# Attention and output projection on 64x64 tiles over three PSUM pairs, with the second normalise on VectorE and a new order, in an 8-core attention + mixture-of-experts kernel

## The chip, the cores and the metric

The kernel runs on the 8 cores of one Trainium2 chip. Each core has a matrix engine (PE), a vector engine (DVE), a scalar engine (ACT), GpSimd (POOL) and a queue engine for transfers (SP). The cores share nothing here: each computes 12 of the 96 columns of the input and loads all weights. The time is the device time of the slowest core in microseconds (us), the median of several executions.

## The reference

x is (1, 64, 96, 64). A column-wise attention (8 heads of 32 channels over the 64 rows of a column) with a gate is added to it, then a mixture of 8 experts of which each token takes two. Cut to what is computed:

```python
xn = _ln_c(x)                                  # mean and variance over the 64 channels
z = (xn - mean) * rsqrt(var + 1e-5) * gamma + beta
q, k, v = z @ Wq, z @ Wk, z @ Wv               # 8 heads of 32
gate = sigmoid(z @ Wg + bg)
a = softmax(q k^T / sqrt(32) + 1e9 * (mask - 1))   # over the 64 rows of one column
x = x + (gate * (a v)) @ Wo + bo
t = _ln_t(x)                                   # second layer norm, no gamma
logits = t @ ffn_Wg + ffn_bg                   # 8 experts, top 2, softmax over the two
for e in range(8):
    h = gelu(t @ W1[e] + b1[e], approximate=False)      # 64 -> 256
    out = out + w_dense[:, e] * (h @ W2[e] + b2[e])     # 256 -> 64
x = x + out
```

All of it is in float32.

## The kernel before

A core holds its 12 columns as 6 tiles (p = 0 to 5) of two columns x 64 rows = 128 partitions; two tiles make a group (g = 0 to 2) of 256 tokens. Nothing is scheduled by a planner: every engine runs a list of calls written out by hand at the end of its block, and semaphores tie the lists together.

Products go to eight PSUM banks. Six of them are three pairs, taken in turns: the table `TURNS` (line 63) lists (what, index, pair), and `take_turn` (L709) makes PE wait until the reader of the turn before on the same pair has read it. Banks 6 and 7 lie outside the turns: bank 6 holds first the weights A of the keys, then attend's and out_project's outputs of all tiles (`att_ps`, `oproj_ps`), and both take the sums y of `combine` by the table `Y_BANKS`.

The stages, by their names in the code:

- Start: SP asks for x of group 0, the constants, the mask and then `wgvo` (weights of gate, values and output), ACT for the rest of x and then `wqk` in two halves. SP asks for the mask once the rest of x has landed. `warm_up` (L701) multiplies zeros. `key_weights` (L706) forms A = Wk Wq^T of each head, in two halves on 128x64 tiles, each evacuated by ACT.
- Per group: layer norm on DVE and POOL (`first_norm_stats`, `first_mean_variance`, `first_rstd`, `first_normalised`), `x_transpose` (L725), `z_evac` (ACT), `fill_keys` (L738), `fill_values` (L752), `fill_gate` (L763) and their evacuations (`key_evac` L319 and L459, `val_evac` L325, `gate_tanh` L332).
- Per tile: `scores` (L774), `add_bias` (DVE, L478), `maximum` (DVE, L482), `subtract_max` (POOL, L267), `exps` (ACT, L338), `sums` and `inverse` (DVE, L486, L490), `normalise` (POOL, L272), `prob_transpose` (PE, L784), `probT_evac` (ACT, L343), `attend` (PE, L799: eight products of 128x64 tiles, where half of the value weights are zeros), `apply_gate` (DVE, L496), `out_project` (PE, L809: four products of 128x64), `residual` (DVE, L503), statistics of the second norm on DVE (L507, L511).
- Per group: `second_rstd` and `second_normalised` (POOL, L247 to L254), `x2_transpose` (L818), `z2_evac` (DVE, L517), `logits` (L830), `read_logits`, `choose`, `choice_tanh` and `choice_weights` (top two of eight and their weights), `weights_transpose` (L871) and `out_bias` (L883).
- Per unit u = 0 to 11 (four per group, two experts each): `hidden` (L843), `gelu` (ACT, L353, two per unit), `combine` (L862), `accumulate` (DVE, L574 to L584: a sum into x_all for the first expert, into second_sum for the second), and per group `add_out_bias` (L590), `add_sums` (L595) and the store on SP (L222).

One matrix product in float32 is two PE instructions in the trace, so counts of the trace are twice those of the order of instructions.

## Time and profile before

| | |
|---|---|
| Median of 3 runs | 63.16 us (62.83 to 63.55) |
| Profiled execution | 63.65 us |
| Span of its slowest core (core 4) | 61.8 us |
| Spans of the eight cores | 60.1 to 61.8 us |
| PE busy | 52.6 us (85%), 1266 instructions |
| PE weight load busy | 40.9 us (66%) |
| DVE busy | 39.9 us (65%), 169 instructions |
| ACT busy | 39.3 us (64%), 91 instructions |
| POOL busy | 24.6 us (40%), 39 instructions |
| Granted PE clock, mean of core 4 | 0.997 |

The profile is taken by the hardware on each core; times in it count from the start of the core's span. The engines overlap, so their busy times don't add up to the span. Rows of the timeline give the start, how long it took, the engine and line, and in brackets the idle time before and who ended it; a matmul's end is modelled, and consecutive blocks overlap by the depth of PE's pipeline. So the cost of a block of matmuls is read from its start to the start of the next.

### The profile page before, as it was taken

To read this page: it belongs to the slowest core of one execution; us is meant where nothing else is said; L and a number is where in the kernel's file an instruction comes from. 1 tells how busy PE (TensorE), PEld (TensorE's weight loads), DVE (VectorE), ACT (ScalarE), POOL (GpSimd) and SP (SyncE) were. 2 spreads that over 40 slices of the span, in tenths; PEclk is the share of its full clock that TensorE was granted. 3 is DMA by queue.
4 is the path that set the end of the run, shared out by engine and by line. 5 is a ranking of instruction groups with operands and counts; after the bars stand their busy time and mean duration, and the time that the engine had idled before them with its cause. 6 is when DMAs were issued, how large, how long until landed. Compare 5 with 4: busy or idle time off the path is not lost.

```text
span 61.8 us, 2985 instructions; the slowest of 8 cores (60.1 to 61.8 us)
## 1 busy us (share of the span) xinstructions
PE 52.6 (85%) x1266; PEld 40.9 (66%) x1266; DVE 39.9 (65%) x169; ACT 39.3 (64%) x91; POOL 24.6 (40%) x39
## 2 busy tenths in 40 slices
PE   3998986969387997778799999999999999999800
PEld 2552364557146786667688978878898988799800
DVE  2994526799999394788750599504889149519660
ACT  0622429786943999799089847599922899794000
POOL 5728706066689875789739000000840000000000
PEclk9999999999999999999999999999999999999998
DMA  0679503796510000000000000000001000010001
GB/s 0 180 140 251 116 27 58 260 300 210 192 11 0 11 0 5 11 0 0 0 16 0 11 0 11 0 0 11 0 0 53 0 0 11 0 42 5 11 0 42
DMA packets 2261, 3.06 MB, mean 50 GB/s; under 512 B 840, under 2 KB 1864, under 8 KB 2120
## 3 DMA queue, kind: packets, MB, share of 16 engines
q1 hardware_dynamic: 1816, 2.42, 15.0%
q10 hardware_dynamic: 432, 0.46, 3.0%
q8 instruction: 10, 0.16, 1.1%
q14 instruction: 3, 0.02, 0.1%
HBM read 2.68 MB, written 0.20 MB: 47 GB/s over the span
## 4 chain that ended last, share of the span: by engine, by line
PE 65%; DMA 12%; ACT 9%; DVE 5%; issue 4%; SPq 1%; DVEq 0%
PE ps L862 19%; PE ps L843 17%; DMA wgvo_in<-in_wgvo 7%; PE ps L799 6%; DMA x_all<-in_x 5%; PE ps L774 5%; PE ps L784 5%; ACT keys L319 3%; PE ps L738 3%; ACT prob L338 3%; PE ps L818 2%; ACT probT L343 2%; PE ps L752 2%; PE ps L809 2%; PE ps L763 2%
## 5 line engine op out<-in xcount | busy, mean ns | idle before, releaser
L353 ACT ACTIVATE hid<-ps,const 128x256 f32<-128x256 f32 x48 | 18.1, 501 | 3.5 <-PE ps L843 3.5
L862 PE MATMUL ps<-w_sb,hid 128*64 128x64 f32 x384 | 12.7, 223 | 0.1
L862 PEld LDWEIGHTS ps<-w_sb,hid 128*64 128x64 f32 x384 | 11.9, 138 | 0.4 <-issue 0.2
L843 PE MATMUL ps<-z,w_sb 64*64 64x256 f32 x192 | 11.9, 380 | 0.0
L843 PEld LDWEIGHTS ps<-z,w_sb 64*64 64x64 f32 x192 | 7.7, 133 | 1.4 <-ACT hid L353 0.2
L574 DVE SCALAR_TENSOR_TENSOR x_all<-ps,wexp,x_all 128x64 f32<-128x64 f32 x24 | 5.7, 279 | 2.8 <-PE ps L862 2.6
L272 POOL TENSOR_TENSOR prob<-prob,row_inv 128x512 f32<-128x512 f32 x6 | 6.3, 1043 | 2.8 <-DVE row_inv L490 2.8
L267 POOL TENSOR_TENSOR score<-score,row_max 128x512 f32<-128x512 f32 x6 | 6.2, 1043 | 2.6 <-DVE row_max L482 2.6
L774 PE MATMUL ps<-keys,z_both 64*64 64x256 f32 x48 | 4.5, 394 | 2.7 <-ACT keys L319 1.5
L799 PE MATMUL ps<-probT,vals 128*64 128x64 f32 x96 | 4.6, 229 | 1.2 <-ACT probT L343 0.8
L343 ACT ACTIVATE probT<-ps 128x512 f32<-128x512 f32 x6 | 3.6, 605 | 3.0 <-PE ps L784 2.9
L496 DVE SCALAR_TENSOR_TENSOR gated<-gate_t,ps 128x256 f32<-128x256 f32 x6 | 2.5, 422 | 4.5 <-PE ps L799 4.5
L799 PEld LDWEIGHTS ps<-probT,vals 128*64 128x64 f32 x96 | 3.7, 137 | 2.3 <-issue 1.1
L701 PE MATMUL ps<-warm 128*64 128x256 f32 x10 | 4.3, 593 | 1.0 <-DVE warm L597 1.0
L478 DVE TENSOR_TENSOR score<-ps,mask_bias 128x512 f32<-128x512 f32 x6 | 4.1, 682 | 1.1 <-PE ps L774 0.9
L247 POOL TENSOR_SCALAR var_eps<-meanvar 128x2 f32<-128x2 f32 x3 | 0.7, 233 | 10.2 <-DVE meanvar L511 10.0
L774 PEld LDWEIGHTS ps<-keys,z_both 64*64 64x64 f32 x48 | 1.7, 131 | 4.4 <-ACT keys L319 2.8
L319 ACT ACTIVATE keys<-ps 128x512 f32<-128x512 f32 x5 | 2.9, 594 | 2.2 <-PE ps L738 2.2
L584 DVE SCALAR_TENSOR_TENSOR second_sum<-ps,wexp,second_sum 128x64 f32<-128x64 f32 x18 | 4.2, 275 | 0.0
L784 PE MATMUL ps<-ident,prob 64*64 64x64 f32 x192 | 4.1, 223 | 0.0
L486 DVE TENSOR_REDUCE row_sum<-prob 128x8 f32<-128x512 f32 x6 | 4.1, 678 | 0.0
L482 DVE TENSOR_REDUCE row_max<-score 128x8 f32<-128x512 f32 x6 | 4.0, 673 | 0.1
(75 smaller groups left out, 85.8 us busy)
## 6 DMA issues: line engine op xcount, KB each, us to landing
w_sb<-in_w SPq DMA_DIRECT2D x1, 1024.0 KB, 7.6
w_sb<-in_w SPq DMA_DIRECT2D x1, 512.0 KB, 10.0
wqk_in<-in_wqk ACTq DMA_DIRECT2D x2, 160.0 KB, 3.6
wgvo_in<-in_wgvo SPq DMA_DIRECT2D x1, 320.0 KB, 4.6
mask_bias<-in_mask SPq DMA_DIRECT2D x1, 192.0 KB, 2.5
out<-x_all SPq DMA_DIRECT2D x3, 64.0 KB, 1.5
x_all<-in_x ACTq DMA_DIRECT2D x1, 128.0 KB, 3.1
x_all<-in_x SPq DMA_DIRECT2D x1, 64.0 KB, 2.6
```

Of the source, the lines that this page charges most:

```text
L267: g_.tensor_tensor(sc, sc, over_keys(row_max[:, p, :]), ALU.subtract).then_inc(sub_done, 1)
L272: g_.tensor_tensor(pr, pr, over_keys(row_inv[:, p, :]), ALU.mult).then_inc(prob_ready, 1)
L319: a_.activation(keys[:, g, i:HB:2, :], src, ACT.Copy).then_inc(key_read[g][i], 1)
L343: a_.activation(dst, pair_of(PROB_T, p)[:, :, 0:GT], ACT.Copy).then_inc(probT_read, 1)
L353: last = a_.activation(hid[:, m, e, :], pair_of(HIDDEN, u)[:, e, GT * f:GT * f + GT], ACT.Gelu, bias=col(K_B1 + 2 * (m % BP) + e))
L574: last = v_.scalar_tensor_tensor(x_all[:, k, :], y[:, k % GP, 0, :], wexp[:, k, 2 * pair:2 * pair + 1], x_all[:, k, :], ALU.mult, ALU.add)
L701: t_.matmul(ps[0:C, 2, 0:2 * P], warm[:, :], warm[:, :].unsqueeze(1).broadcast_to([P, 2 * P // C, C]), start=True, stop=True)
L774: last = t_.matmul(dst[half(ip), b, 0:GT], z_both[half(b), g, tok], keys[half(b), g, :, tok], start=True, stop=True)
L784: last = t_.matmul(dst[half(q), i, S * r:S * r + S], prob[half(i), p, c:c + S], ident[half(i), half(i)], start=True, stop=True)
L799: last = t_.matmul(att_ps[r:r + 2 * CH, b // 2, S * ip:S * ip + S], vals[:, p // GP, ip, HB * (p % GP) + b, :], probT[:, p, ip, b, :], sta ...
L843: last = t_.matmul(dst[half(b), e, GT * f:GT * f + GT], w1_sb[half(e), c:c + C], z2[half(e), g, :], start=True, stop=True)
L862: last = t_.matmul(ps[half(i), Y_BANKS[u], c:c + C], hid[:, 2 * u + f, e, tok], w2_sb[:, 2 * (2 * (u % EP) + f) + e, :], start=(f == 0), s ...
```

## The change

The edit has these parts:

1. `attend` multiplies on 64x64 tiles: 16 products per tile with the contraction cut in two halves of 64 partitions, the halves to the two banks of the pair. `vals` is laid out anew (128 partitions, 24 x 32 zeros between the heads, zeroed by POOL alone), and `val_evac` reads a bank over 128 partitions instead of 64 partitions over both banks.
2. `out_project` multiplies on 64x64 tiles: 8 products, the two halves of the contraction to two banks; `residual` adds them one after the other (L505, L507), the second waiting for the first.
3. Both take turns on the three pairs (ATT and O_PROJ in `TURNS`) instead of sharing bank 6. The banks 6 and 7 are then `combine`'s alone, in turns from the start. `combine` stays on 128x64 tiles.
4. `key_weights` forms A from 32-row tiles (8 products of 64 columns per half), in four banks with one evacuation for both halves. `warm_up` is a product of 64x128 on a 64x64 tile, in groups of 6, 2, 3 and 2 instead of 4 and 1.
5. `second_normalised` goes from POOL to DVE (L520). `first_variance` of group 0 goes from POOL to DVE (L447).
6. The rest of x is asked for by SP, third, and no longer by ACT ahead of `wqk`.
7. `add_sums` comes ahead of a group's last `accumulate`, which then adds both experts' sums into x_all.
8. The order of calls is new on PE, ACT, DVE and POOL.

The diff, cut to its core (of the table of turns two lines stand):

```diff
-    (X_T, 0, 0), (KEY, 0, 1), (X_T, 1, 2), (VAL, 0, 0), (SCORE, 0, 1), (KEY, 1, 2), (SCORE, 1, 1), (X_T, 2, 0),
...
+    (X_T, 0, 0), (KEY, 0, 1), (GATE, 0, 2), (X_T, 1, 0), (SCORE, 0, 1), (KEY, 1, 0), (SCORE, 1, 2), (GATE, 1, 1),
...
+    (PROB_T, 5, 0), (ATT, 4, 2), (O_PROJ, 3, 1), (X2_T, 0, 0), (ATT, 5, 2), (O_PROJ, 4, 1), (HIDDEN, 0, 0),
...
-Y_BANKS = (7, 7, 7, 6, 7, 6, 7, 6, 7, 6, 7, 6)
-AO_BANK = 6
+Y_BANKS = (7, 6, 7, 6, 7, 6, 7, 6, 7, 6, 7, 6)
...
+            sp.dma_start(x_all[:, GP:TILES, :], x[:, GP:TILES, :]).then_inc(x_rest_loaded, 16)
             sp.wait_ge(x_rest_loaded, 16)
...
-            act.dma_start(x_all[:, GP:TILES, :], x[:, GP:TILES, :]).then_inc(x_rest_loaded, 16)
...
-            def key_weights(b):
-                act.wait_ge(a_done, b + 1)
-                a_.activation(key_columns(b), A_BANKS[b], ACT.Copy, scale=score_scale).then_inc(wkey_ready, 1)
+            def key_weights():
+                act.wait_ge(a_done, 2)
+                a_.activation(wkey[:, :].rearrange("p (r c) -> p r c", r=HB), a_banks, ACT.Copy, scale=score_scale).then_inc(wkey_ready, 1)
...
-                v_.tensor_tensor(x_all[:, p, :], x_all[:, p, :], oproj_ps, ALU.add).then_inc(res_done, 1)
+                src = pair_of(O_PROJ, p)
+                v_.tensor_tensor(x_all[:, p, :], x_all[:, p, :], src[:, 0, 0:C], ALU.add).then_inc(half_res, 1)
+                dve.wait_ge(half_res, p + 1)
+                v_.tensor_tensor(x_all[:, p, :], x_all[:, p, :], src[:, 1, 0:C], ALU.add).then_inc(res_done, 1)
...
+                if pair == EP - 1:
+                    dve.wait_ge(sums_added, g + 1)
...
                 pe.wait_ge(wqk_loaded[b], 16)
                 for copy in range(2):
-                    last = t_.matmul(ps[C * copy:C * copy + C, 6 + b, 0:HB * C], wqk_in[:, b, 0:C], wqk_in[:, b, C:], start=True, stop=True)
+                    for r in range(HB):
+                        rows = slice(CH * r, CH * r + CH)
+                        last = t_.matmul(a_banks[half(copy), r, half(b)], wqk_in[rows, b, 0:C], wqk_in[rows, b, C + C * r:2 * C + C * r],
+                                         start=True, stop=True, tile_position=(CH * r, C * copy))
...
             def attend(p):
+                g, k = divmod(p, GP)
+                dst = take_turn(ATT, p)
...
-                if p >= 1:
-                    pe.wait_ge(res_done, p)
                 for ip in range(2):
-                    for b in range(HB):
-                        r = 2 * CH * (b % 2)
-                        last = t_.matmul(att_ps[r:r + 2 * CH, b // 2, S * ip:S * ip + S], vals[:, p // GP, ip, HB * (p % GP) + b, :],
-                                         probT[:, p, ip, b, :], start=True, stop=True)
+                    for h in range(2):
+                        for j in range(2):
+                            for q in range(2):
+                                last = t_.matmul(dst[half(j), q, S * ip:S * ip + S], vals[half(q), g, ip, k, j, CH * h:CH * h + 2 * CH],
+                                                 probT[half(q), p, ip, 2 * j + h, :], start=(h == 0), stop=(h == 1))
...
             def out_project(p):
+                dst = take_turn(O_PROJ, p)
...
                 for f in range(2):
                     for i in range(2):
-                        last = t_.matmul(oproj_ps[half(i), :], gated[:, p, f, half(i)], wo_half[:, f, :], start=(f == 0), stop=(f == 1))
+                        for r in range(2):
+                            last = t_.matmul(dst[half(i), r, 0:C], gated[half(r), p, f, half(i)], wo_half[half(r), f, :],
+                                             start=(f == 0), stop=(f == 1))
...
-                    pe.wait_ge(second_added, earlier[-1] + 1)
-                elif Y_BANKS[u] == AO_BANK:
-                    pe.wait_ge(res_done, TILES)
+                    for signal, count in unit_summed(earlier[-1]):
+                        pe.wait_ge(signal, count)
```

How the order moves, first on PE, at the place where attention ends and the experts begin. In the kernel before L784 is prob_transpose, L799 attend, L862 combine, L809 out_project, L818 x2_transpose, L843 hidden, L830 logits, L871 weights_transpose. From prob_transpose(4) to combine(1), before:

```order
L784 MATMUL ps<-ident,prob 64x64 x16
L843 MATMUL ps<-z,w_sb 64x256 x16
L784 MATMUL ps<-ident,prob 64x64 x16
L799 MATMUL ps<-probT,vals 64x64 x8
L862 MATMUL ps<-w_sb,hid 64x64 x16
L809 MATMUL ps<-wo_half,gated 64x64 x4
L818 MATMUL ps<-ident,xhat 64x64 x8
L843 MATMUL ps<-z,w_sb 64x256 x8
L830 MATMUL ps<-const,z 64x8 x4
L871 MATMUL ps<-ident,wexp 64x64 x4
L799 MATMUL ps<-probT,vals 64x64 x8
L862 MATMUL ps<-w_sb,hid 64x64 x16
```

After the change L815 is prob_transpose, L832 attend, L844 out_project, L854 x2_transpose, L879 hidden, L866 logits and L897 combine. From attend(3) to combine(0) and (1):

```order
L832 MATMUL ps<-probT,vals 64x64 x16
L815 MATMUL ps<-ident,prob 64x64 x16
L832 MATMUL ps<-probT,vals 64x64 x16
L844 MATMUL ps<-wo_half,gated 64x64 x8
L854 MATMUL ps<-ident,xhat 64x64 x8
L832 MATMUL ps<-probT,vals 64x64 x16
L844 MATMUL ps<-wo_half,gated 64x64 x8
L879 MATMUL ps<-z,w_sb 64x256 x8
L866 MATMUL ps<-const,z 64x8 x4
L879 MATMUL ps<-z,w_sb 64x256 x16
L844 MATMUL ps<-wo_half,gated 64x64 x8
L897 MATMUL ps<-w_sb,hid 64x64 x32
```

Before, the first two hidden units and combine(0) stood ahead of attend(4), attend(5), out_project(4) and (5); now only out_project(5) is left behind hidden(0), and combine(0) and (1) stand side by side.

On PE at the start, where scores(0) waits: L769 is fill_keys, L794 fill_gate, L756 x_transpose, L805 scores, L734 key_weights, L727 warm_up.

```order
L727 MATMUL ps<-warm 64x128 x3
L756 MATMUL ps<-ident,xhat 64x64 x8
L727 MATMUL ps<-warm 64x128 x2
L769 MATMUL ps<-z_both,wkey 64x256 x8
L794 MATMUL ps<-z_both,wgvo_in 64x256 x4
L756 MATMUL ps<-ident,xhat 64x64 x8
L805 MATMUL ps<-keys,z_both 64x256 x4
```

fill_gate(0) stands ahead of x_transpose(1) and scores(0); before, the same place held fill_values(0) behind x_transpose(1).

On POOL, subtract_max (L268) and normalise (L273) of the changed kernel, and behind them second_rstd (L255, L257):

```order
L268 TENSOR_TENSOR score<-score,row_max 128x512 x3
L273 TENSOR_TENSOR prob<-prob,row_inv 128x512
L268 TENSOR_TENSOR score<-score,row_max 128x512
L273 TENSOR_TENSOR prob<-prob,row_inv 128x512
L268 TENSOR_TENSOR score<-score,row_max 128x512
L273 TENSOR_TENSOR prob<-prob,row_inv 128x512
L268 TENSOR_TENSOR score<-score,row_max 128x512
L273 TENSOR_TENSOR prob<-prob,row_inv 128x512 x3
L255 TENSOR_SCALAR var_eps<-meanvar 128x2
L257 TENSOR_TENSOR rstd<-var_eps,neg_half 128x2
```

Before, second_rstd(0) and second_normalised(0) stood between normalise(3) and normalise(4), and the subtraction of tile 2 behind normalise(0).

## Rows read from the trace of the kernel before

**Rows 1.** Head of the page: span of the slowest core and of all

```profile
span 61.8 us, 2985 instructions; the slowest of 8 cores (60.1 to 61.8 us)
```

**Rows 2.** The chain that ended last, by engine, from the page

```profile
PE 65%; DMA 12%; ACT 9%; DVE 5%; issue 4%; SPq 1%; DVEq 0%
```

**Rows 3.** Table of stretches: busy us (x instructions) by engine, clock, DMA

```profile
24.00:30.00 6.00, 4.70 (x143) 3.93 (x144) 4.66 (x18) 4.78 (x8) 4.33 (x8) 1.00 0.02 4
30.00:36.00 6.00, 5.99 (x192) 5.22 (x192) 2.70 (x19) 4.21 (x11) 3.05 (x5) 1.00 0.03 7
```

**Rows 4.** Timeline of PE: start, us, engine, line, operation, out<-in, count

```profile
20.39 0.69 PE L799 MATMUL ps<-probT,vals 128*64 128x64 f32 x16
21.00 0.69 PE L784 MATMUL ps<-ident,prob 64*64 64x64 f32 x32
21.62 0.45 PE L809 MATMUL ps<-wo_half,gated 128*64 128x64 f32 x8
...
30.09 0.69 PE L784 MATMUL ps<-ident,prob 64*64 64x64 f32 x32
30.58 1.94 PE L843 MATMUL ps<-z,w_sb 64*64 64x256 f32 x32
32.31 0.67 PE L784 MATMUL ps<-ident,prob 64*64 64x64 f32 x32
```

**Rows 5.** Timeline of PE, the last combines

```profile
56.44 2.09 PE L862 MATMUL ps<-w_sb,hid 128*64 128x64 f32 x64
```

**Rows 6.** Groups of instructions: count, then busy us, mean ns, idle before

```profile
L353 ACT ACTIVATE hid<-ps,const 128x256 f32<-128x256 f32 x48 | 18.1, 501 | 3.5 <-PE ps L843 3.5
...
L267 POOL TENSOR_TENSOR score<-score,row_max 128x512 f32<-128x512 f32 x6 | 6.2, 1043 | 2.6 <-DVE row_max L482 2.6
...
L452 DVE TENSOR_SCALAR xhat<-x_all,meanvar,rstd 128x64 f32<-128x64 f32 x6 | 1.6, 310 | 0.6 <-POOL rstd L243 0.6
...
L503 DVE TENSOR_TENSOR x_all<-x_all,ps 128x64 f32<-128x64 f32 x6 | 1.3, 213 | 3.6 <-PE ps L809 3.6
```

**Rows 7.** Chain of waits, the transfers in it: start, us, what

```profile
0.72 3.06 DMA x_all<-in_x
...
4.17 4.58 DMA wgvo_in<-in_wgvo
```

**Rows 8.** Timeline of PE at the start

```profile
7.24 0.65 PE L701 MATMUL ps<-warm 128*64 128x256 f32 x2
8.06 1.09 PE L738 MATMUL ps<-z_both,wkey 64*64 64x256 f32 x16 [0.17 <-ACT z_both L314]
...
10.34 0.66 PE L774 MATMUL ps<-keys,z_both 64*64 64x256 f32 x8 [0.52 <-DVE keys L459]
```

**Rows 9.** Timeline of POOL, the first subtract_max and the last normalise

```profile
12.62 1.04 POOL L267 TENSOR_TENSOR score<-score,row_max 128x512 f32<-128x512 f32 x1 [1.95 <-DVE row_max L482]
...
29.90 1.04 POOL L272 TENSOR_TENSOR prob<-prob,row_inv 128x512 f32<-128x512 f32 x1 [0.39 <-DVE row_inv L490]
```

**Rows 10.** Timeline of DVE, the first apply_gate and the last add_sums

```profile
21.12 0.42 DVE L496 SCALAR_TENSOR_TENSOR gated<-gate_t,ps 128x256 f32<-128x256 f32 x1 [1.16 <-PE ps L799]
...
59.54 0.29 DVE L595 TENSOR_TENSOR x_all<-x_all,second_sum 128x128 f32<-128x128 f32 x1
```

**Rows 11.** Timeline of ACT, probT_evac(4)

```profile
30.85 0.60 ACT L343 ACTIVATE probT<-ps 128x512 f32<-128x512 f32 x1 [1.57 <-PE ps L784]
```

**Rows 12.** Chain of waits from x2_transpose(0) to logits(0)

```profile
28.66 0.61 PE ps L818 x16
...
29.29 0.43 DVE z L517
29.72 0.25 issue
```

**Rows 13.** Timeline of PE of core 5, hidden(0) and (1)

```profile
28.62 1.94 PE L843 MATMUL ps<-z,w_sb 64*64 64x256 f32 x32
```

**Rows 14.** Timeline of PE of core 0, the two last warm-ups

```profile
7.87 1.11 PE L701 MATMUL ps<-warm 128*64 128x256 f32 x2
```

## What the change does to the time: the prediction

> **What bounds the kernel now.** I read the head of the page, then the chain of waits, then the table of stretches, then the timelines of PE, DVE and POOL side by side. The profiled execution took 63.65 us, of which the slowest core's span is 61.8 [rows 1], so 1.85 lie around it. The median of the three timed runs is 63.16: I work out a difference on this execution and take it from 63.16. The spans run from 60.1 to 61.8, and the time is that of the unluckiest core.
>
> The chain of waits is 65% PE [rows 2], but not evenly. From 24 to 30 us PE is busy 4.70 of 6.00 us, from 30 to 36 it is 5.99 of 6.00 [rows 3]. So there are two stages. Up to the first hidden(0) at 30.58 [rows 4] each tile's softmax goes round through DVE, POOL, ACT and PE, and everybody waits for somebody. From there to the last combines, which start at 56.44 and take 2.09, to 58.53 [rows 5], PE has work nearly without a hole. The end is **the start of hidden(0), plus PE's work behind it, plus a tail**. ACT is no bound behind 30.58: gelu takes 18.1 us for 12 units [rows 6], 1.51 a unit, while PE takes 0.87 for a unit of hidden (30.58 to 32.31 is two [rows 4]) and 1.04 for one of combine (2.09 for two [rows 5]), 1.91 together.
>
> **Term 1, PE's work behind the start of hidden(0).** Before: 58.53 - 30.58 = 27.95. The new order does prob_transpose(5), attend(4), attend(5) and out_project(4) ahead of hidden(0), and logits(0) behind it.
>
> What is one worth? The 32 instructions of a prob_transpose take 0.49 (30.09 to 30.58) where hidden follows on the same 64x64 tiles, but 0.62 (21.00 to 21.62) where out_project follows on 128x64 tiles [rows 4]. I take the difference, 0.13, as the price of a change of tile shape. Attend's 16 instructions take 0.61 (20.39 to 21.00 [rows 4]), so 0.48 without the change, and out_project's 8 half of that, 0.24. Removed from behind hidden(0): 0.49 + 2 x 0.48 + 0.24 = 1.69. Added: logits(0), 0.12 (8 instructions at 15 ns, prob_transpose's pace). Changes of shape behind hidden(0), counted in the order of instructions: 11 before, 7 now, 4 x 0.13 = 0.52 less. Sum: -1.69 + 0.12 - 0.52 = **-2.1**, so 25.85.
>
> What an attend costs on 64x64 tiles no row shows. It becomes 32 instructions of 64 columns spread over four tiles, as prob_transpose is, so I take that block's 0.49; the upper bound is the 0.87 of 16 instructions of 256 columns [rows 4], the lower one 0.24, half of 0.49. So the block itself costs what it did, and the changes of shape around it are saved. The Trainium skill ("TensorE: Matmul & The Clock Gate", section "Wait — 56ns, not 53.3ns?") says that start-to-start never drops below about 25 ns however few columns there are. By that rule attend would take 32 x 25 = 0.80, and the time would be that of rival E. The trace does not agree: 32 instructions in 0.49 are 15 ns each.
>
> New waits behind hidden(0), walked along the turns: out_project(5) takes pair 0 from HIDDEN 0 and so waits for gelu(1); combine(1) waits for gelu(3); x2_transpose(2) takes pair 2 from LOGIT 1 and waits for read_logits(1), which has choose(0), second_normalised(1) and (2), residual(5) and accumulate(0) ahead of it on DVE. I put each at 0.1, between 0 and 0.3, together **+0.3**. The rest is covered: hidden(3) (0.87) hides z2_evac(1), and banks 7 and 6 in turn let combine(1) run while accumulate(0) still waits for its weights.
>
> **Term 2, the start of hidden(0).** Before: 30.58. I walk the new order.
>
> To scores(0). The rest of x is asked for third on SP instead of first on ACT's queue, about 0.9 later as an estimate. It landed 3.06 after it was asked for, at 3.78, and wgvo, which SP asks for behind it, at 8.75 [rows 7]. With half of the delay passed on wgvo lands at 9.2 (bounds 8.75 and 9.65). fill_gate(0) now stands in PE's queue ahead of scores(0) and waits for it: 9.2, plus 0.43 for fill_gate (half of hidden's 16 instructions), plus 0.25 for x_transpose(1) (half of a prob_transpose), 9.9 against 10.34 [rows 8]: -0.4. The same wait hides what the first part gains or loses. fill_keys(0) started at 8.06 [rows 8]; the 32-row key weights (16 instructions of 64 columns a block, between 0.25 and 0.87), one ACT evacuation in place of two and first_variance on DVE shift it by some tenths, and it is done by about 9.0 in either case. If wgvo landed at once, those tenths would be the price. The zeroing of vals was waited for on neither engine.
>
> Scores(0) to the last normalise. POOL is the longest line, 12 operations of 1.04 [rows 6], 12.5 us. The first started at 12.62, the last ended at 30.94 [rows 9], so 5.8 went into waits and other work: DVE stood 1.16 before apply_gate(0) with later maxima and sums behind it [rows 10], and second_rstd and second_normalised stood ahead of normalise(4) on POOL. Now the adds of bias and maxima of all tiles and the sums up to tile 3 stand ahead of apply_gate(0), and POOL's second work behind normalise(5). It starts at 12.2; I keep 0.8 and 1.0 for the second and third maximum (their scores wait for turns) and 0.4 for later ones: 12.2 + 12.5 + 2.2 = 26.9.
>
> Hidden(0) does not come 4 us earlier for that, since DVE and the turns now bind. prob_transpose(5) takes pair 0 from O_PROJ 2 and waits for residual(2), now two dependent adds of 0.21 [rows 6] and a hop, with apply_gate(1) and (2), residual(1) and two pairs of statistics ahead on DVE. I get 27.5, so prob_transpose(5) at 27.6. Then comes a series, because x2_transpose(0) takes the same pair: 0.76 to ACT's evacuation (30.09 [rows 4] to 30.85 [rows 11]) and 0.60 for it, 0.15 back to PE, 0.63 from x2_transpose (28.66) to z2_evac (29.29), 0.43 for that, 0.25 to PE [rows 12]: 27.6 + 2.8 = 30.4. apply_gate(3) and (4), residual(3) and second_normalised(0), at about 0.31 an instruction as for first_normalised [rows 6], fit in beside it. I add 0.2 for stops like those put down to "issue", whose places move with the code. So **hidden(0) starts at 30.6, +0.0**. Bounds: 28.62, where the earliest core had it [rows 13]; and 32.6, with 0.25 more at each of eight hops of the last stretch.
>
> **Tail.** add_sums (0.29) leaves the end. But accumulate(10) and add_sums now keep DVE busy past the end of combine(11), so of the 1.30 from 58.53 to 59.83 [rows 10] only 0.1 goes: **-0.1**.
>
> **Sum:** -2.1 + 0.3 + 0.0 - 0.1 = -1.9. Span 59.9, and **63.16 - 1.9 = 61.3**.
>
> **The rivals.**
>
> (B) The turns don't bind. hidden(0) starts at 29.5, midway between the cores' 28.62 and 30.58: 1.1 less, 60.2. For it speaks the early last normalise, against it that prob_transpose, out_project and x2_transpose share pairs. 0.14.
>
> (C) PE starts at its lower clock. The granted clock reads 1.00 even at the start, but two warm-ups took 0.65 behind x_transpose(0) on the slowest core [rows 8] and 1.11 on core 0 [rows 14]: the levels of 2.4 and 1.2 GHz. The new start gives PE other work ahead of this point, shorter warm-ups in three groups, and more cores may be at the lower level when keys and gates are filled. Then x_transpose(0), the warm-ups ahead of it, fill_keys(0) and fill_gate(0) cost 0.25 + 0.9 + 0.9 + 0.4 more, less 0.5 that the wait for wgvo hides: 1.95, so 63.2, no change. The Trainium skill ("TensorE: Matmul & The Clock Gate", section "What's actually happening") says that the throttled state is the default and that activity releases it. 0.16.
>
> (D) Slower: DVE becomes the pacer of attention. It takes on six adds (6 x 0.21) and six instructions of second_normalised (6 x 0.31), 3.1 us, and every attend, out_project and prob_transpose waits for a reader of its pair. If 2.9 of it lies on the path that my walk does not have there, hidden(0) starts at 33.5: 64.2. From a start at 33.1 on the kernel is slower. Against it: DVE stood idle before its gates. 0.08.
>
> (E) Attend goes slower on four tiles than a transpose does. At 0.80, between 0.49 and 0.87, six attends cost 1.8 more, all on the path: 63.1. The floor cited above gives this number. 0.02, since the row shows 15 ns.
>
> (A) The forecast, 0.60, by itself 60.5 to 62.2.
>
> **How the numbers follow.** The time is A's, 61.3. The range 60.0 to 62.9 holds A, most of B and part of C, near 8 in 10. About 1% (0.6 us) is what a measurement can tell from no change. Faster by over 1%: A and B, 0.74; within 1%: C and E, 0.18; slower: D, 0.08.
>
> **What would show it.** Right: hidden(0) between 29.6 and 31.6 on the slowest core; 25.7 to 26.6 us from there to the end of combine(11); attends that take 0.45 to 0.55; the last normalise over by 28; scores(0) between 9.4 and 10.4, behind fill_gate(0) and wgvo. Wrong: attends above 0.6; waits of PE above 0.3 ahead of combines 2 to 11; warm-ups and fill_keys(0) at doubled durations on the slowest core; hidden(0) behind 32.6.

## The result, and the profile after

The changed kernel takes **69.72 us** (median, 68.94 to 72.12) against 63.08 (62.83 to 63.55) for the one before: a ratio of 1.10, 95% interval [1.082, 1.118]. An execution in which the cores of one die ran longer at a lower clock than those of the other is left out of the ratios, and where too few were left no ratio is given. The forecast was 61.3, with a range to 62.9. It is wrong by over 8 us and has the wrong sign.

A *record* below is one line of the trace for one pass of a matmul (each product in the code makes two), and a *stop* is idle time of PE put down to "issue". First the page: head, chain by engine, attend's group. Beside [rows 1] and [rows 2], issue has gone from 4% to 7%, DVE from 5% to 9%.

```profile
span 68.2 us, 3362 instructions; the slowest of 8 cores (64.1 to 68.2 us)
...
PE 75%; DVE 9%; issue 7%; ACT 3%; POOL 2%; DVEq 0%
...
L832 PE MATMUL ps<-probT,vals 64*64 64x64 f32 x192 | 5.0, 224 | 3.7 <-issue 3.7
```

Next PE's timeline on the slowest core, core 7, against [rows 4] and [rows 8].

```profile
8.49 1.98 PE L769 MATMUL ps<-z_both,wkey 64*64 64x256 f32 x16
...
11.53 1.08 PE L805 MATMUL ps<-keys,z_both 64*64 64x256 f32 x8
...
24.94 1.13 PE L832 MATMUL ps<-probT,vals 64*64 64x64 f32 x42
26.91 0.51 PE L832 MATMUL ps<-probT,vals 64*64 64x64 f32 x20 [0.84 <-issue]
...
29.05 0.34 PE L832 MATMUL ps<-probT,vals 64*64 64x64 f32 x7
30.85 0.58 PE L832 MATMUL ps<-probT,vals 64*64 64x64 f32 x25 [1.46 <-issue]
...
31.72 0.66 PE L832 MATMUL ps<-probT,vals 64*64 64x64 f32 x32
32.19 0.43 PE L844 MATMUL ps<-wo_half,gated 64*64 64x64 f32 x16
...
34.60 0.62 PE L832 MATMUL ps<-probT,vals 64*64 64x64 f32 x26 [1.35 <-issue]
...
35.25 0.39 PE L879 MATMUL ps<-z,w_sb 64*64 64x256 f32 x2
```

Three things are to be seen. fill_keys(0) lasts 1.76 (8.49 to 10.25, the next block) where it took 0.9, so scores(0) starts at 11.53, not 9.9. An attend that is not stopped takes 0.47 (31.72 to 32.19), as forecast. But three attends are stopped in their middle, 0.84 + 1.46 + 1.35 = **3.65 us**, waiting for nothing that the profile names. The other cores of this execution have the same three stops, 2.5 to 3.1 in sum. hidden(0) starts at 35.25 instead of 30.6.

Behind hidden(0) the cores differ: span and granted clock of two, then stretches of core 7 (columns as in [rows 3]).

```profile
core 1: 64.6 us, clock 0.996
...
core 7: 68.2 us, clock 0.917
```

```profile
38.00:40.00 2.00, 2.00 (x70) 1.83 (x66) 1.15 (x6) 2.00 (x6) 0.29 (x2) 0.98 0.03 8
40.00:42.00 2.00, 2.00 (x56) 1.64 (x56) 1.23 (x5) 1.02 (x4) 0.62 (x1) 0.81 0.00 0
```

Cores 0, 1, 4, 5 need 26.7 us from hidden(0) to the last combine (core 1: 34.45 to 61.19). Cores 2, 3, 6, 7 fall to a granted clock of 0.81 at about 40 and need 29.6. The kernel is slower without that clock too: in the execution of 68.94 us all eight cores have a mean of 0.99 or more, and its slowest core still spans 67.1.

**The whole sum, on core 7:** the forecast on this execution was 63.65 - 1.9 = 61.75. Start of hidden(0) +4.65, PE's work behind it 29.6 instead of 26.15: +3.45, the end behind PE's last combine 3.35 instead of 3.17: +0.2, the time around the span 1.76 instead of 1.85: -0.1. That makes 69.95; 69.96 was measured.

### The profile page after: what moved, and what is told of

Its sections match the earlier page's. It is cut to its first block, busy times and chain, and to the rows that moved or that the text cites. A ratio compares the mean times of both kernels' runs of the same rounds, so it can differ in the third digit from the quotient of the medians.

```text
span 68.2 us, 3362 instructions; the slowest of 8 cores (64.1 to 68.2 us)
## 1 busy us (share of the span) xinstructions
PE 58.0 (85%) x1450; PEld 47.8 (70%) x1450; DVE 42.2 (62%) x181; ACT 37.5 (55%) x90; POOL 19.9 (29%) x32
## 4 chain that ended last, share of the span: by engine, by line
PE 75%; DVE 9%; issue 7%; ACT 3%; POOL 2%; DVEq 0%
PE ps L897 19%; PE ps L879 18%; PE ps L727 9%; PE ps L769 6%; PE ps L832 5%; PE ps L805 3%; ACT keys L316 3%; DVE score L479 3%; PE ps L844 3%; PE ps L815 2%; DVE x_all L583 2%; PE ps L854 2%; POOL prob L273 2%; PE ps L756 1%; PE ps L734 1%
## 5 line engine op out<-in xcount | busy, mean ns | idle before, releaser
L897 PE MATMUL ps<-w_sb,hid 128*64 128x64 f32 x384 | 14.2, 240 | 0.1
L897 PEld LDWEIGHTS ps<-w_sb,hid 128*64 128x64 f32 x384 | 13.3, 153 | 1.1 <-ACT hid L350 0.5
L879 PE MATMUL ps<-z,w_sb 64*64 64x256 f32 x192 | 13.9, 422 | 0.0
L879 PEld LDWEIGHTS ps<-z,w_sb 64*64 64x64 f32 x192 | 9.2, 148 | 1.0
L583 DVE SCALAR_TENSOR_TENSOR x_all<-ps,wexp,x_all 128x64 f32<-128x64 f32 x30 | 7.2, 279 | 3.7 <-PE ps L897 2.5
L832 PE MATMUL ps<-probT,vals 64*64 64x64 f32 x192 | 5.0, 224 | 3.7 <-issue 3.7
L727 PE MATMUL ps<-warm 64*64 64x128 f32 x26 | 6.5, 424 | 1.0 <-DVE warm L620 1.0
L268 POOL TENSOR_TENSOR score<-score,row_max 128x512 f32<-128x512 f32 x6 | 6.3, 1043 | 2.6 <-DVE row_max L483 2.6
L832 PEld LDWEIGHTS ps<-probT,vals 64*64 64x64 f32 x192 | 3.9, 134 | 4.2 <-issue 4.1
L273 POOL TENSOR_TENSOR prob<-prob,row_inv 128x512 f32<-128x512 f32 x6 | 6.2, 1044 | 1.3 <-DVE row_inv L491 1.3
L727 PEld LDWEIGHTS ps<-warm 64*64 64x64 f32 x26 | 5.0, 220 | 1.2 <-DVE warm L620 1.0
L815 PE MATMUL ps<-ident,prob 64*64 64x64 f32 x192 | 4.1, 221 | 0.9 <-ACT gate_t L329 0.5
L805 PE MATMUL ps<-keys,z_both 64*64 64x256 f32 x48 | 4.1, 429 | 0.8 <-ACT keys L316 0.8
L815 PEld LDWEIGHTS ps<-ident,prob 64*64 64x64 f32 x192 | 3.6, 134 | 1.2 <-ACT gate_t L329 0.6
L769 PE MATMUL ps<-z_both,wkey 64*64 64x256 f32 x48 | 4.2, 474 | 0.0
```

The costliest lines, as they stand in the source:

```text
L268: g_.tensor_tensor(sc, sc, over_keys(row_max[:, p, :]), ALU.subtract).then_inc(sub_done, 1)
L273: g_.tensor_tensor(pr, pr, over_keys(row_inv[:, p, :]), ALU.mult).then_inc(prob_ready, 1)
L583: return v_.scalar_tensor_tensor(total[:, k, :], y[:, e, k % GP, :], wexp[:, k, 2 * pair + e:2 * pair + e + 1], total[:, k, :], ALU.mult, ...
L727: t_.matmul(ps[0:C, WARM_BANK, 0:2 * C], warm[0:C, :], warm[0:C, :].unsqueeze(1).broadcast_to([C, 2, C]), start=True, stop=True)
L769: last = t_.matmul(dst[half(b), i, GT * (r // 2):GT * (r // 2) + GT], wkey[half(i), c], z_both[half(i), g, :], start=True, stop=True)
L805: last = t_.matmul(dst[half(ip), b, 0:GT], z_both[half(b), g, tok], keys[half(b), g, :, tok], start=True, stop=True)
```

## The experiments

**Theory F:** PE's program reaches it in pieces, and a dense stretch of short products uses a piece up before the next is there. The page counts such pieces under a queue of its own: 10 transfers of 16 KiB in the kernel before, 11 in the changed one. The line of the kernel before:

```profile
q8 instruction: 10, 0.16, 1.1%
```

**Rival Q:** the stops are waits for turns or data that the profile can't name. Beside them: what the start, the order and the smaller parts cost. In the diffs a minus is the kernel that the experiment starts from.

### The tiles and the warm-ups undone, one at a time

e1_att128 (the changed kernel, attend and its values on 128x64 tiles as before, and with them the old `val_evac` over 64 partitions):

```diff
-for h in range(2): for j in range(2): for q in range(2):
-    t_.matmul(dst[half(j), q, S * ip:S * ip + S], vals[half(q), g, ip, k, j, CH * h:CH * h + 2 * CH], probT[half(q), p, ip, 2 * j + h, :], ...)
+for b in range(HB):
+    t_.matmul(att_ps[r:r + 2 * CH, b // 2, S * ip:S * ip + S], vals[:, g, ip, HB * k + b, :], probT[:, p, ip, b, :], ...)
```

> The changed kernel, but attend is again eight products of 128x64 tiles (into the first bank of its pair), with the layout of the values and of the transposed probabilities that this needs; its turns, and all orders, stay. PE has 96 matmul records fewer. Theory F (PE's own program comes in pieces of 16 KiB over the instruction queue, at least 3.4 us apart, 256 PE instructions each, and blocks of 64-column products on four tiles use a piece up in less): the three stops put down to issue inside attend (0.84, 1.46, 1.35 us on core 7 of the changed kernel) shrink to under 1.0 us in sum, hidden(0) comes at 31.5 to 33 instead of 34.0 to 35.3, and the time falls by 2 to 3 us. Rival Q (turns and DVE pace the attention stage, the stops are only where the wait shows): hidden(0) stays at 34 or later, time within 0.7 us of the changed kernel's.

Measured: 68.65, ratio 1.073 [1.065, 1.082], some 1.7 us less than the changed kernel's 1.10, where 2 to 3 were expected. hidden(0) at 32.5 to 36.7: only two of the eight cores lie in the expected 31.5 to 33. One stop of 0.5 to 1.1 is left in an attend on each core, and on four cores one of 0.65 to 0.93 stands inside a prob_transpose, ahead of record 460. On core 3:

```profile
28.21 0.34 PE L819 MATMUL ps<-ident,prob 64*64 64x64 f32 x6 [0.93 <-issue]
```

This run and those further down with the old layout of the values (e4, e6, e14) have a wait of their own that neither the kernel before nor the changed one has. An evacuation of values over 64 partitions takes 586 ns, over 128 partitions with half of the columns 397 (core 1 of the changed kernel), and in the new order PE waits for it. On core 1 of e1 (L787 is fill_values, L809 scores; times of the weight load):

```profile
L325 ACT ACTIVATE vals<-ps x6: 579/586/593, 16.5 to 20.3; 64x512 f32<-64x512 f32 x6
...
  PEld ps L809: 1.2, 1
  PEld ps L787: 0.9, 1
```

On this core the products then start 0.48 and 0.75 late, which the timeline puts down to "issue" though it is a wait for data; in the changed kernel the weight load waits 0.4 once, and no product starts late for it. So e1 shows less than attend's whole share.

e2_oproj128 (out_project on 128x64 tiles, one residual add):

```diff
-for r in range(2): t_.matmul(dst[half(i), r, 0:C], gated[half(r), p, f, half(i)], wo_half[half(r), f, :], ...)
+t_.matmul(dst[half(i), 0, 0:C], gated[:, p, f, half(i)], wo_half[:, f, :], ...)
```

> The changed kernel, but out_project is again four products of 128x64 tiles and residual one add; attend stays on 64x64. 48 matmul records fewer on PE, ahead of and between the attends, so the boundaries of 16 KiB pieces fall elsewhere in the code. Theory F: the stops put down to issue leave the places they have now (behind 42 instructions of attend(1) and (2), behind 7 of attend(3), behind 4 of attend(5)), move to later instructions, also outside attend, and sum to about 1 us less than the 2.6 to 3.7 of the changed kernel. Rival T (a 64x64 attend stalls on its own tiles): the stops stay inside attends, at the same places.

Measured: 69.83, ratio 1.094 [1.084, 1.104]. The last stop now stands inside an out_project. Counted from PE's first record as 0, the stops of the changed kernel stand ahead of records 460, 585 and 710, those here ahead of 460, 585 and 709. The place in the program stayed, the block standing there changed. In the kernel before, records 212, 335 and 583 have such stops (a scores and two attends, 0.28 to 0.64 each). Rival Q has no reason for that. That the stops would become smaller was a miss: these three make 1.7 to 3.9, and four cores have one more of 0.9 to 2.6 ahead of record 213.

e3_warmold (the old warm-ups) and e4_all_undone (all three):

```diff
-warm_up(6); key_weights(0); warm_up(2); key_weights(1); warm_up(3); x_transpose(0); warm_up(2)
+warm_up(4); key_weights(0); key_weights(1); x_transpose(0); warm_up(1)
```

> The changed kernel with the warm-up products of before (four and one of 256 columns on 128x64 tiles, in their old places) and everything else as changed. Theory C (the new start leaves PE at its lower clock level until about 12.5 us): fill_keys(0) takes 0.9 again instead of 1.76 to 1.98 on most cores, scores(0) starts at 9.5 to 10.5 instead of 11.4, and the time falls by 1.0 to 1.5 us. If the later stops swallow the gain (theory F, fetches run on from a fixed start and pace the attention stage), hidden(0) moves by under 0.5 us.

> The changed kernel with attend and out_project on 128x64 tiles, one add in residual, and the old warm-ups, so that the new order, the turns, second_normalised on DVE, the 32-row key weights and the order of transfers are left of the change. If theories F and C are the whole of the slowdown: hidden(0) at 29.5 to 31 and 61 to 62.5 us, at or below the kernel before (63.1). If the new order itself is slower: above 64 us.

Measured: e3 70.12 (68.62 to 71.42; the undisturbed execution is the one of 68.62, against 63.80 for the kernel before), e4 66.43, ratio 1.036 [1.026, 1.046]. By its own expectation e4 says that stops and start are not the whole of the slowdown: it is above 64, so the new order itself is slower. e3 wins its microsecond at the start (scores(0) at 10.2 to 10.7) and has nothing of it at hidden(0), 33.7 to 36.8. PE's stops on its core 1, each ending at the start of the row:

```profile
22.70 0.50 PE L832 MATMUL ps<-probT,vals 64*64 64x64 f32 x18 [0.41 <-issue]
...
26.21 0.34 PE L832 MATMUL ps<-probT,vals 64*64 64x64 f32 x6 [0.99 <-issue]
...
30.12 0.35 PE L832 MATMUL ps<-probT,vals 64*64 64x64 f32 x9 [1.39 <-issue]
...
34.15 0.39 PE L832 MATMUL ps<-probT,vals 64*64 64x64 f32 x10 [1.62 <-issue]
```

They end 3.5, 3.9 and 4.0 apart: from 22.7 on PE goes at the pace of something else, and what is won ahead of it turns into stop.

### The number of records

e5_pad96 (the kernel before, with 96 records of extra short products ahead of hidden(0), whose result nobody reads):

```diff
+def short_products():
+    for n in range(16):
+        t_.matmul(ps[0:C, 6, 8 * n:8 * n + 8], warm[0:C, :], warm[0:C, 0:8], start=True, stop=True)
```

> The kernel before with 48 short products more (64x64 tiles, 8 columns of zeros, into bank 6, which nobody uses at the time), 16 each ahead of scores(0), scores(2) and scores(4), where PE stands idle for 0.52, 0.49 and 1.05 us: 96 matmul records more, nothing else is changed, and no reader waits for them. The runs so far have their stops at matmul records 335, 460, 585 and 710 in every kernel, whatever stands there. Theory F (fetch in pieces of 256 PE instructions, 125 records with what lies between, at least 3.4 us apart): records 335, 460 and 585 now stand 96 earlier in the work, so there are stops at these same record numbers, two or three of them on every core, and hidden(0), record 610 instead of 514, comes 1.0 to 2.5 us later than in the kernel before; the time grows by 2 to 4%. Rival N (stops have to do with 64x64 attends or the new order, the number of instructions is no matter): at most the products' own 0.3 us, no measurable difference.

Measured: 66.83, ratio 1.039 [1.029, 1.048]. The time fell into the expected 2 to 4%, but for another reason, so that is luck. The expected stops mostly did not come: 0.2 ahead of record 711 on three cores, 0.2 to 0.3 ahead of 462 on two, 0.8 to 1.1 ahead of 215 on two. The extra products all lie on one tile and took their own time: 32 records 1.73 us (9.27 to 11.00 on core 1), 54 ns each, so that hidden(0) comes at 31.4 to 33.2, some 2.8 later than in the kernel before. (The expectation also speaks of stops ahead of 335 in every kernel; the changed kernel has none there.) The expectation missed: **more records alone make no stop, they must also be fast.**

e11_probT_half_records (the changed kernel, prob_transpose as 8 wide products of 128 columns):

```diff
-for i in range(2): t_.matmul(dst[half(q), i, S * r:S * r + S], prob[half(i), p, c:c + S], ident[half(i), half(i)], ...)
+t_.matmul(dst[half(q), 0, P * r:P * r + P], prob[:, p, c:c + S], ident[:, :], ...)
```

> The changed kernel with prob_transpose as 8 products of 128 columns over 128 rows in place of 16 of 64 columns over 64 rows: half of its records, 96 fewer in the program ahead of hidden(0), but more time of PE's own for each of its blocks (about 0.85 us against 0.49, some 2 us over the six). Theory of the fetch: the stops are fewer or smaller by up to 3 us (96 records are three quarters of a piece), so the kernel is 1 to 2.5 us faster than the changed one though PE has more work of its own. Rival (the stops are waits for data of the turns): the added work of PE shows, and it is 1 to 2 us slower than the changed one.

Measured: 69.57 (68.58 to 71.86), ratio 1.088 [1.080, 1.096], no different from the changed kernel. Its PE on core 7:

```profile
25.12 1.09 PE L814 MATMUL ps<-ident,prob 128*64 128x128 f32 x16
...
29.39 0.34 PE L842 MATMUL ps<-wo_half,gated 64*64 64x64 f32 x7 [0.39 <-issue]
```

The stops shrank as expected, from 3.65 on the changed kernel's core 7 to 0.35 + 0.39 here, and lie between 0.1 and 1.6 on all cores. But each prob_transpose takes 1.03 (25.12 to 26.15), not 0.85, so six cost 3.2 more, about what the stops had cost. The time that both theories gave was wrong.

### The pace measured by itself

e9_tail_rates (the kernel before, and behind everything PE does, blocks of extra products):

```diff
+for n in range(records // 2):
+    i, d = n % 2, n // 2 % 2
+    t_.matmul(ps[half(d), 2 + i, 0:columns], ident[half(i), half(i)], z_both[half(i), 0, 0:columns], start=True, stop=True)
...
+pe.wait_ge(group_done, NG); block_of(512, 64); block_of(512, 128); block_of(256, 256)
```

> The kernel before, with three blocks of extra products at PE's end, after its last combine and its cores' hand-over: 512 records of 64 columns on four 64x64 tiles, then 512 records of 128 columns, then 256 records of 256 columns, written to banks that nobody reads any more. The result is that of before; the extra blocks are pure extra time. Theory of the program's fetch (a piece of 16 KiB, some 125 matmul records, arrives 3.4 to 4.0 us after PE has crossed into the piece before it): the first block, which takes 15 ns a record in the attends of the changed kernel, is stopped four times and takes 14 to 16 us in all; the second, at about 27 to 32 ns a record (3.4 to 4 us for 125), is stopped little or not; the third, at 54 ns or more, not at all. Rival (the stops are something of the attends' own, their operands or banks or turns): the first block takes 7.7 to 8.5 us with no stop.

PE's timeline on core 1:

```profile
59.38 3.13 PE L720 MATMUL ps<-z_both,ident 64*64 64x64 f32 x196 [1.36 <-DVE x_all L595]
63.48 2.09 PE L720 MATMUL ps<-z_both,ident 64*64 64x64 f32 x128 [0.97 <-issue]
67.21 2.10 PE L720 MATMUL ps<-z_both,ident 64*64 64x64 f32 x128 [1.63 <-issue]
70.66 3.01 PE L720 MATMUL ps<-z_both,ident 64*64 64x64 f32 x128 [1.36 <-issue]
74.11 26.49 PE L720 MATMUL ps<-z_both,ident 64*64 64x128 f32 x700 [0.44 <-issue]
```

Its page counts twice the pieces of the kernel before, for 2546 records instead of 1266, one for every 256 of PE's instructions:

```profile
q8 instruction: 20, 0.33, 1.4%
```

No attend, no turn, no reader, and the stops are there, **every 128 records** (256 instructions with their weight loads). PE runs 128 records in about 2.1 us, but goes on only 3.45 to 3.73 us after it last did (up to 4.0 on other cores). Where the products have 128 columns (29 ns a record, 3.7 us for 128) there are stops of 0.28 on some cores, with 256 columns none. The 512 short records take about 12.2 us, of which the three stops are 3.96, so they would run in some 8.2; 14 to 16 were expected, so the form was right and the size too high.

The table of stretches shows what PE waits for (core 1 again; the two last columns are DMA's share and GB/s):

```profile
64.40:64.80 0.40, 0.40 (x41) 0.40 (x36) 0.00 (x0) 0.00 (x0) 0.00 (x0) 1.00 0.00 0
64.80:65.20 0.40, 0.40 (x43) 0.40 (x36) 0.00 (x0) 0.00 (x0) 0.00 (x0) 1.00 0.14 41
...
68.20:68.60 0.40, 0.40 (x40) 0.40 (x36) 0.00 (x0) 0.00 (x0) 0.00 (x0) 1.00 0.15 41
```

41 GB/s for 0.40 us is 16 KiB, and nothing else moves there. The piece crosses close to 65.0, 1.5 after PE went on at 63.48, and PE goes on again at 67.21, 2.2 after it. So it goes round: 68.2 and 70.66, 71.7 and 74.11. The changed kernel has the same transfers 2.2 to 2.6 ahead of the end of each of its stops; on core 1, where they end at 26.66, 30.05 and 33.81:

```profile
24.20:24.60 0.40, 0.35 (x22) 0.38 (x26) 0.40 (x3) 0.00 (x0) 0.40 (x1) 1.00 0.16 41
...
27.80:28.20 0.40, 0.40 (x37) 0.40 (x32) 0.23 (x2) 0.40 (x1) 0.31 (x1) 1.00 0.14 41
...
31.20:31.60 0.40, 0.40 (x43) 0.40 (x34) 0.38 (x2) 0.40 (x1) 0.00 (x0) 1.00 0.16 41
```

e13_tail_program (with `product` on four tiles as in e9) asks whether the length of the program or the number of matmuls sets the place:

```diff
+for n in range(256): pe.wait_ge(group_done, 1); pe.wait_ge(group_done, 2); product(n, 64)
+for m in range(16):
+    for n in range(8): product(n, 64)
+    for n in range(8): product(n, 256)
```

> The kernel before with two blocks of extra products at PE's end, behind its last combine: 256 products of 64 columns on four 64x64 tiles, each with two waits ahead of it on a semaphore that has long had its value; then 16 times 8 products of 64 columns followed by 8 of 256, all on the same four tiles. The result is that of before. In the earlier run of this kind the stops came every 128 products (256 instructions, a weight load and a product each) and 3.45 to 3.73 us apart. If they come from the program's length, a product of the first block is now up to four instructions, so its stops come every 64 products and still about 3.45 us apart, and the block takes 12 to 14 us for half of the products; the second block, 64 records of 15 ns and 64 of 54 ns in each piece, 4.4 us, has no stop and takes 8.8 us. If they come with the number of matmuls (or of recorded matmuls), the first block has stops every 128 products and takes 5 to 8 us; if they come with the columns or the banks, the second block is stopped too.

The expectation counts products where the stops go by records; 256 products are 512 records. The two blocks, and the transfers of 16 KiB, on core 1:

```profile
59.60:93.30 33.70, 33.68 (x502) 33.09 (x503) 0.00 (x0) 0.00 (x0) 0.00 (x0) 1.00 0.02 4
93.30:111.65 18.35, 18.35 (x524) 17.77 (x522) 0.00 (x0) 0.00 (x0) 0.00 (x0) 1.00 0.01 4
```

```profile
64.80:65.00 0.20, 0.20 (x7) 0.20 (x5) 0.00 (x0) 0.00 (x0) 0.00 (x0) 1.00 0.38 82
...
91.60:91.80 0.20, 0.20 (x7) 0.20 (x5) 0.00 (x0) 0.00 (x0) 0.00 (x0) 1.00 0.41 82
96.00:96.20 0.20, 0.20 (x18) 0.20 (x12) 0.00 (x0) 0.00 (x0) 0.00 (x0) 1.00 0.30 82
...
109.20:109.40 0.20, 0.20 (x19) 0.20 (x14) 0.00 (x0) 0.00 (x0) 0.00 (x0) 1.00 0.30 82
```

The waits cost far more than was expected, 66 ns a record (33.7 us for 512), so the first block is too slow to be stopped, and the expected stops missed. The question is answered by the transfers: five from 64.8 to 91.6, one every 6.7 us or 102 records, where the second block has one every 4.4 us (96.0 to 109.2) or 128 records at 34 ns. Instructions that are no matmuls use the piece up too: the place goes by the program's length. The second block runs with no stop at (15 + 54) / 2 ns a record: **short products mixed with wide ones escape.**

### The changed kernel again, and why cores differ

e8_after_again:

> The changed kernel once more, on the chip of these runs, as the reference for the variants: 1.08 to 1.12 of before by all theories, stops at records 460, 585 and 710.

Measured: 70.74 against 64.32. In the profiled execution core 0 has a span of 68.6 at clock 1.000, so the lower clock is not needed for a bad core. Its PE, then two stretches of it:

```profile
20.09 0.44 PE L769 MATMUL ps<-z_both,wkey 64*64 64x256 f32 x3 [2.08 <-issue]
...
30.51 0.51 PE L832 MATMUL ps<-probT,vals 64*64 64x64 f32 x20 [1.82 <-issue]
```

```profile
16.00:17.00 1.00, 0.86 (x35) 0.55 (x26) 1.00 (x3) 0.74 (x2) 0.61 (x1) 1.00 0.88 344
17.00:17.80 0.80, 0.80 (x13) 0.47 (x11) 0.80 (x3) 0.80 (x3) 0.25 (x1) 1.00 0.46 109
```

PE is stopped 2.08 at record 213, and the load of the expert weights still runs at 344 GB/s on this core until after 17; on core 1, where it ended by 15, this stop is absent. The piece itself crosses late on core 0, at 17.7, and PE goes on at 20.09, 2.4 after it; on core 1 it crossed at 14.9. But on core 6 it crossed at 13.2, with no stop at this place, although the load ran there as long:

```profile
16.00:17.00 1.00, 1.00 (x28) 0.76 (x27) 1.00 (x4) 1.00 (x4) 0.09 (x1) 1.00 0.84 328
```

So the load does not hold the piece back on every core; that it does so on some is an inference, not tried by moving the load. hidden(0) came at 38.58 on core 0.

### The new order alone

e6_order_only (the kernel before with the new order, second_normalised on VectorE and the sums early; tiles, warm-ups and key weights as before) and e14_order_sums_late, which also puts the sums back. The diff is that of e6 against the kernel before, and e14 has its minus lines again:

```diff
-accumulate(3); add_sums(0) ... accumulate(11); add_sums(2)
+add_sums(0); accumulate(3) ... add_sums(2); accumulate(11)
```

> The changed kernel with attend and out_project on 128x64 tiles, one add in residual, the warm-ups and the key weights of before. What is left: the order, the turns for attend and out_project, the alternating Y banks, second_normalised and first_variance on DVE, add_sums ahead of the last accumulate, and SP asking for the rest of x. Hidden(0) is record 578 (514 before, 602 with the new key weights and the old warm-ups, 754 in the changed kernel). Theory F: 24 records fewer than the run before it is a fifth of a piece, 0.3 to 0.7 us: 65.7 to 66.1 at the level of that chip, still 2.5 to 3.5% above before, since more than half a piece more stands ahead of hidden(0). Rival K (the 32-row key weights themselves cost, by their tiles or clock): 1 us or more less.

> The new order with everything else undone that can be (attend and out_project on 128x64 tiles, the old warm-ups and key weights) and now the sums behind the last accumulate as in before too. What stays of the change is the order and second_normalised on VectorE. Against the run of the new order alone (65.97): PE's 0.41 of waits before a combine behind hidden(0) goes, and the tail is 0.15 shorter, so 65.4 (65.1 to 65.8); hidden(0) still at 32 to 33.4, with one stop of 0.9 to 1.5 ahead of it. Against before it stays 1 to 2.5% slower, since work moved ahead of hidden(0) pays for itself only in part. Rival: the sums have nothing to do with that wait, and it is within 0.1 of 65.97.

Measured: e6 65.97, ratio 1.027 [1.016, 1.039]; e14 65.69, ratio 1.031 [1.023, 1.038]. In both hidden(0) starts at 31.7 to 33.9 and PE needs 26.8 to 27.4 behind it, about 1.1 less than before (28.0 to 28.5). There is one stop of 0.9 to 1.5 in an out_project, and small ones ahead of it (0.47 in fill_values, up to 0.9 in scores), most of them the waits for the old evacuation of values described under e1. PE on core 1 of e6, weight load and products:

```profile
17.10 0.89 PEld L783 LDWEIGHTS ps<-wgvo_in,z_both 64*64 64x64 f32 x32 [0.90 <-ACT vals L327]
17.13 1.10 PE L783 MATMUL ps<-wgvo_in,z_both 64*64 64x128 f32 x32 [0.48 <-issue]
```

The order brings back behind hidden(0) what it says, and pays more ahead of it. But these runs are the order with the old values, and they make it look worse than it is in the changed kernel, by up to about 1 us: PE's late starts there sum to 1.2 on core 1 (0.48, 0.16 and 0.61), against 0.37 for the changed kernel's wait at the same place. The order with the new layout of the values alone was not tried. Between e6 and e14 nothing is told apart: the tail became 0.18 shorter as expected (3.24 instead of 3.42 on core 0), the wait of 0.4 before a combine stayed, and the intervals of the two ratios overlap.

### Parts alone in the kernel before

e10_before_warmnew (the new warm-ups, as in the diff of e3 backwards):

> The kernel before with the changed kernel's warm-up products alone, nothing else of it. If the slower keys of the changed kernel (1.76 us for 16 of fill_keys(0) against 0.9) come from the warm-ups, they are slow here as well, scores(0) starts 1 to 1.5 us later than in before, and hidden(0) some 0.5 to 1 us later; the time is then 0.3 to 1 us above before. If they come from the 32-row key weights, the start is that of before and so is the time within 0.3 us.

Measured: 66.99, ratio 1.053 [1.046, 1.060]. PE at the start on core 1:

```profile
5.41 1.12 PE L706 MATMUL ps<-wqk_in 128*64 128x256 f32 x4 [1.61 <-DMA wqk_in<-in_wqk]
6.46 1.11 PE L701 MATMUL ps<-warm 64*64 64x128 f32 x4
...
11.29 1.98 PE L738 MATMUL ps<-z_both,wkey 64*64 64x256 f32 x16
13.05 0.65 PE L725 MATMUL ps<-ident,xhat 64*64 64x64 f32 x16
```

fill_keys(0) takes 1.76 (11.29 to 13.05) here too, 110 ns a record where it was 55: PE is at 1.2 GHz, not 2.4, though the granted clock reads 1.00. So the short warm-ups cause it, not the key weights: e3 has the new key weights with the old warm-ups, and its fill_keys(0) takes 0.9. Which of their properties does it (64x64 tiles, 128 columns, the grouping) is open. The loss is over three times the most that I expected, since the warm-ups and key weights ahead of the keys run slowly as well.

e12_before_sums_early (the diff of e6, alone):

> The kernel before with the sums of the last tile taken ahead of the last accumulate, nothing else of the change. Only the end after PE's last combine is touched: 0 to 0.3 us faster, by the 0.1 us which the prediction gave this part. Rival: the last accumulate is delayed by it and the end is 0.1 to 0.3 us later. Within 0.5 us either way.

Measured: 64.7 against 63.33, ratio 1.020 [1.013, 1.026], a miss. PE's work behind hidden(0) takes 28.9 to 29.4 where it took 28.0 to 28.5; a wait before a combine, 0.37 on core 0, is a part of that. On DVE, the sums and the last accumulate both still come behind PE's last combine (57.78), so the tail of core 0 is 3.44 instead of 3.25.

```profile
44.28 1.15 PE L878 MATMUL ps<-w_sb,hid 128*64 128x64 f32 x32 [0.37 <-DVE x_all L575]
```

```profile
57.86 0.29 DVE L610 TENSOR_TENSOR x_all<-x_all,second_sum 128x128 f32<-128x128 f32 x1
58.28 0.99 DVE L575 SCALAR_TENSOR_TENSOR x_all<-ps,wexp,x_all 128x64 f32<-128x64 f32 x4
```

e7_before_dvenorm (second_normalised on VectorE, in before's order):

```diff
-pool.wait_ge(rstd2_ready, g + 1) ... g_.tensor_scalar(xhat2[:, k, :], ...)
+dve.wait_ge(rstd2_ready, g + 1) ... v_.tensor_scalar(xhat2[:, k, :], ...)
```

> The kernel before with second_normalised on DVE alone (behind apply_gate(2)'s neighbours, ahead of apply_gate(3), of z2_evac(1) and behind accumulate(3)); PE's program is untouched. Theory F and the walk: POOL's normalise(4) and (5) come up to 1.2 us earlier, but PE's program sets hidden(0); time within 0.5 us of before, either side. Rival D of the prediction (DVE paces attention): 0.5 to 1 us slower.

Measured: 66.94 (65.69 to 67.17); the undisturbed execution is the one of 65.69, against 63.66 to 64.32 for those of the kernel before, so it is slower by 1.4 us or more, a miss. On core 1 PE waits 0.82 and 1.11 for xhat before x2_transpose(0) and (1): in this order the part that rival D speaks of does cost. No version beats the kernel before.

## Why the prediction was wrong

**Term 1, PE's work behind hidden(0): right in its mechanism, 0.5 too low** on the cores that kept their clock. 25.85 + 0.3 were forecast, 26.7 measured there, just above the 26.6 I gave, 0.36 of it two waits for DVE's x_all (0.19 and 0.17). On the slowest core, for which the forecast was given, it is 29.6. The price of an attend (0.49 against 0.47) and the changes of shape held. So rival E fell: 32 records in 0.47 us are 15 ns each. The floor of about 25 ns in the Trainium skill ("TensorE: Matmul & The Clock Gate", section "Wait — 56ns, not 53.3ns?") would make that 0.80, as an estimate; on four tiles the measurement decides against it.

**Term 2, the start of hidden(0): wrong, by 4.65 us.** Two steps failed.

The first is "I add 0.2 for stops like those put down to 'issue', whose places move with the code". They cost 2.5 to 3.65 on the cores of this execution (2.82 on core 1), up to 6.4 on core 0 of e8. Their places do not move: they are the edges of PE's program pieces (e2, e9), and their size is what a piece takes to come less what PE takes to use it up. The change put 240 more records ahead of hidden(0) (754 against 514), at 15 ns each, and drew the wide products away from between them: the 125 records from the stop at 30.85 to the next one run in 2.1 us on core 7, and a piece takes 3.4 to 4.0. The kernel before had small stops of the same kind on seven of its cores, and I took them for noise. The Trainium skill ("Runtime: NRT & Kernel Launch", section "Instruction fetch mechanics") says that the sequencer fetches its program in 16 KiB blocks of 256 instructions and that crossing one is "mostly hidden". The 16 KiB and the 256 instructions (128 records with their weight loads) agree with e9. The hiding holds in e13 at 34 ns a record, no longer on every core in e9 at 29 (0.28), and not at 16.

The second is rival C, rated 0.16, which happened: all cores, not some, filled keys at the lower level, and scores(0) started at 11.43 to 12.32 instead of 9.9, at least +1.5, where C had 1.95. The last normalise ended at 29.2 on core 7, not by 28. But e3 shows that the start is worth nothing once the pieces set the pace: with the old warm-ups scores(0) came a microsecond earlier and hidden(0) no earlier.

Start and stops make 1.6 + 3.65 on core 7, 5.25, of which 0.2 was forecast; that is 0.4 more than the 4.65, and where it was hidden I have not traced.

These two are not the whole. Tiles and warm-ups undone, e4 still stands at 1.036, and with the old key weights too, e6 at 1.027. hidden(0) of e6 is at 32.6 in the mean of its cores, that of the kernel before at 29.4. My estimate of the 3.2: 1.2 for the stop at a piece's edge, about 0.9 for the old values, and the rest, 1.1, for the 1.69 of PE's work that the order moves ahead of hidden(0). The walk of Term 2 gave that work no price of its own. How it divides in the changed kernel stays open.

**Rival D** (DVE as pacer) had a start of hidden(0), 33.5, near the measured 34.0 to 35.3, and the wrong cause: in the timelines PE stands before "issue", not before DVE. Its time, 64.2, is far off.

**The tail:** -0.1 forecast, +0.1 measured (3.30 to 3.37, before 3.25 to 3.28), and e12 says why: the early sums put two dependent steps behind PE's last combine.

**Lower clock behind hidden(0)**, 2.9 us on four cores: not foreseen and **not settled**. It shows in some executions of the changed kernel, of e3 and e11, rarely in the kernel before. e8 shows that a core is as late without it, by its stops.

Not tried: the new order with the new values and the old tiles and warm-ups, a version whose weights come later, away from the first pieces, and one that lays wide hidden products between the attends.

## What to carry to other kernels

Count a block's instructions as well as its time: where PE runs 128 records in less than 3.5 us, one such stretch after another, its program does not arrive in time, and there splitting a product over more tiles makes the kernel slower. Put wide products between such blocks, and look in a timeline for "issue" at places that stay when the code there changes. "issue" on the products alone can still be a wait for data that the row of the weight load names. A microsecond won ahead of such a stretch is lost in it; and warm-ups must be judged by the duration of the first real block behind them.

## What was not expected of the hardware

A piece of the program is seen in the table of stretches as 16 KiB (82 GB/s in 0.2 us). In e9 it starts 1.0 to 1.6 us after PE has gone on with the one before, and PE goes on with it 2.2 to 2.7 us later. In e13 two waits on a value long reached cost about 0.1 us a product (66 ns a record; without waits 16 in e9). The granted clock reads 1.00 while products take twice their time (e10, 110 ns a record instead of 55).
